# Audio tower on one core: dx and its low part on GpSimd instead of VectorE, the rounding of dx at a later group

### What does this kernel compute?

```
h = patches(x) @ W.T + pos                      # 16 sequences, 249 tokens, 128 channels
y = layernorm(h)
for i in range(2):                              # two scan layers, 16 states a channel
    dt = softplus(y @ Wdt[i] + bdt[i])
    Bm = y @ WB[i] + bB[i];  Cm = y @ WC[i] + bC[i]
    a  = exp(dt[..., None] * A[i])
    b  = (dt * y)[..., None] * Bm[:, :, None, :]
    hs = linear_scan(a, b)                      # hs[t] = a[t] * hs[t-1] + b[t]
    y  = relu(einsum('bldn,bln->bld', hs, Cm) + D_skip[i] * y) @ Wlin[i] + blin[i]
h = h + y @ Wdec + bdec
h = h + moe(layernorm(h))                       # 8 experts, the best two for each token
```

### Which lines change?

The two operations `step_times_y` (dx) and `low_dx` (dx_lo) of slots 0 to 14 go from VectorE to GpSimd; those ahead of slot 0 stay on VectorE. On GpSimd they stand right behind the C product of a pair of groups: in most slots dx behind that of groups 4 and 5, dx_lo behind that of groups 8 and 9. ScalarE's rounding moves from group 7 to group 11. In slots 0 and 2 all places are two groups later; slots 1 and 14 have places of their own (dx next to groups 6 and 7, dx_lo next to 10 and 11, rounding at 13). Both operations keep their shapes.

```
@@ places @@
             def project(o):
                 return dict(wdt=o, z=o + 1, abs=o + 2, wb=o + 3, exp=o + 3, b=o + 3, ln=o + 4, dt=o + 4, wc=o + 5, c=o + 5,
-                            dx=o + 5, dx_hi=o + 7, dx_lo=o + 7)
+                            dx=o + 4, dx_hi=o + 11, dx_lo=o + 8)
...
             if second or before_last:
...
-                          c=8, dx=7, dx_hi=10, dx_lo=9,
+                          c=8, dx=7, dx_hi=13, dx_lo=11,
@@ GpSimd @@
+            def step_times_y(x, layer):
+                pool.wait_ge(dt_done, x + 1)
+                if not early(x, 1):
+                    pool.wait_ge(dxlo_done, x)
+                nc.gpsimd.tensor_tensor(dx[:], dt[:], Y[layer][:], ALU.mult).then_inc(dx_done, 1)
+
+            def low_dx(x):
+                pool.wait_ge(hi_done, x + 1)
+                nc.gpsimd.tensor_tensor(dx_lo[:], dx[:], dx_hi[:].bitcast(f32), ALU.subtract).then_inc(dxlo_done, 1)
...
                     nc.gpsimd.tensor_tensor(hc_all[:, (i % 8) * TOK:(i % 8 + 2) * TOK].rearrange("p (g n) -> p g n", g=2),
                                             state_all[:, i % 4:i % 4 + 2, :], C[par][:].unsqueeze(1).to_broadcast([128, 2, TOK]),
                                             ALU.mult).then_inc(hc_done, 2)
+                    if project and at["dx"] in (i, i + 1):
+                        step_times_y(project[0], project[1])
+                    if project and at["dx_lo"] in (i, i + 1):
+                        low_dx(project[0])
                     for n in (i, i + 1):
                         if route[2] is not None and n in at["scatters"]:
@@ VectorE @@
                         if i == at["dt"]:
                             step(x)
-                        if i == at["dx"]:
-                            step_times_y(x, l)
-                        if i == at["dx_lo"]:
-                            low_dx(x)
```

### Where does the old version spend its time?

The page is one execution under the profiler, slowest core; times in us unless marked ns, Lnnn a source line. Parts: engine busy times, 40 slices in busy tenths (PEclk is TensorE's granted clock), DMA queues, the critical chain, the costliest instruction groups (busy, mean ns, idle before and its releaser), DMA issues. The chain is left out here.

```text
span 751.5 us, 12063 instructions
## 1 busy us (share of the span) xinstructions
PE 545.1 (73%) x2590; PEld 287.1 (38%) x2590; DVE 626.4 (83%) x1245; ACT 405.6 (54%) x818; POOL 470.5 (63%) x394
## 2 busy tenths in 40 slices
PE   3576766776877778777777777757569977999920
PEld 1121222223223223223222322213249867999920
DVE  2189999999999999999999999598837754777748
ACT  1454665675566666666666555443346644666610
POOL 0036556565588578668758857666845566777753
PEclk9965986998998798798699788756769999999965
DMA  9679377667475585756846748184012222221235
GB/s 252 202 191 218 105 181 181 165 172 190 118 198 149 151 210 138 182 150 153 206 121 186 188 127 201 52 209 101 19 43 61 68 67 67 66 64 57 63 130 211
DMA packets 70624, 105.38 MB, mean 140 GB/s; under 512 B 13849, under 2 KB 64926, under 8 KB 70336
## 3 DMA queue, kind: packets, MB, share of 16 engines
q1 hardware_dynamic: 60672, 91.53, 47.2%
q0 software_dynamic: 7616, 9.31, 4.5%
q10 hardware_dynamic: 2304, 4.20, 1.5%
HBM read 81.28 MB, written 15.98 MB: 129 GB/s over the span
## 5 line engine op out<-in xcount | busy, mean ns | idle before, releaser
L445 POOL TENSOR_TENSOR hc_all<-state_all,C 128x996 f32<-128x996 f32 x128 | 280.8, 2194 | 187.6 <-DVE state_all L945 159.1
L945 DVE TENSOR_TENSOR_SCAN state_all<-decay,psum 128x498 f32<-128x498 f32 x256 | 300.1, 1174 | 0.0
L1297 PE MATMUL psum<-S_dx,spreadr 128*128 128x498 f32 x256 | 160.8, 638 | 98.8 <-DVE state_all L945 91.7
L650 ACT ACTIVATE decay<-spreadt,acol 128x496 f32<-128x496 f32 x256 | 177.6, 705 | 74.0 <-DVE state_all L945 68.3
L924 DVE TENSOR_TENSOR psum<-psum,B 128x498 f32<-128x498 f32 x256 | 168.2, 662 | 18.9 <-PE psum L1297 18.2
L1297 PEld LDWEIGHTS psum<-S_dx,spreadr 128*128 128x128 f32 x256 | 55.9, 220 | 256.5 <-DVE state_all L945 199.5
L468 POOL DMA_INDIRECT results<-hT,goes_now x70 | 70.4, 1006 | 44.9 <-issue 22.3
L434 POOL DMA_INDIRECT queue<-staged,seats x64 | 83.3, 1302 | 23.9 <-issue 14.5
L1213 PE MATMUL psum<-hc_all,gath 128*32 128x498 f32 x512 | 85.6, 750 | 9.8 <-POOL hc_all L445 9.8
L1376 PE MATMUL psum<-hc_all 128*128 128x128 f32 x560 | 77.9, 283 | 11.9 <-DVE hc_all L1057 11.3
L1367 PE MATMUL psum<-hT,hc_all 128*128 128x128 f32 x560 | 78.6, 285 | 0.7 <-ACT hT L718 0.7
(11 more groups left out here) (169 smaller groups left out, 635.1 us busy)
## 6 DMA issues: line engine op xcount, KB each, us to landing
spreadt<-steps SPq DMA_DIRECT2D x256, 249.0 KB, 4.1
xg<-queue SPq DMA_DIRECT2D x70, 64.5 KB, 1.9
steps<-dt SPq DMA_DIRECT2D x16, 249.0 KB, 2.7
S_dx<-dx_hi SPq DMA_DIRECT2D x32, 124.5 KB, 3.8
S_dx<-dx_lo SPq DMA_DIRECT2D x32, 124.5 KB, 2.2
moe_all<-w_down SPq DMA_DIRECT2D x1, 2560.0 KB, 15.2
moe_all<-w_up SPq DMA_DIRECT2D x1, 2064.0 KB, 9.1
moe_all<-results SPq DMA_DIRECT2D x8, 256.0 KB, 6.8
```

The costliest lines, as they stand in the source:

```text
L445: nc.gpsimd.tensor_tensor(hc_all[:, (i % 8) * TOK:(i % 8 + 2) * TOK].rearrange("p (g n) -> p g n", g=2), state_all[:, i % 4:i % 4 + 2, :], ...
L650: nc.scalar.activation(decay[i % 4][:, :, 1:LENGTH], spreadt[i % AHEAD][:, :, 1:LENGTH], ACT.Exp, scale=acol[:, layer, group(i):group(i) + ...
L945: nc.vector.tensor_tensor_scan(state[i % 4], decay[i % 4][:].rearrange("p b t -> p (b t)"), bank(DX + i % 4), 0.0, ALU.mult, ALU.add).then ...
L1297: nc.tensor.matmul(bank(DX + i % 4), spreadr[:, g % 8, :], S_dx[par][:, g // 8, :], start=True, stop=True).then_inc(rep_dx, 1)
```

### How fast was the old version?

| | |
|---|---|
| median of three runs | 754.8 us (753.24 to 757.56) |
| profiled execution | 753.3 us, span 751.5 us |
| VectorE busy | 626.4 us, 83% of the span |
| TensorE busy | 545.1 us, 73% |
| GpSimd busy | 470.5 us, 63% |
| ScalarE busy | 405.6 us, 54% |

### Did it help?

Faster: a run takes 1.4% less time than it did.

The changed kernel takes 745.24 us (median of five runs, 740.88 to 748.63) against 754.8 us, also over five runs. The medians are 9.6 us apart. The ratio is 0.9863, 95% interval 0.984 to 0.9886, so by the ratio it is faster by 10.3 us (8.6 to 12.1 us). The profiled execution has a span of 741.0 us, after 751.5 us.

A forecast was written before the change was run, and what follows sets the result against it. The prediction took VectorE, working without a gap, to bound the kernel in the slots. From 754.8 us it took 17.1 us, added 2 us for GpSimd and 4 us for late spreads: 743.7 us, range 737 to 753.

The forecast's parts named there:

- The first term of the prediction: VectorE in slots 0 to 14: two moved operations of 0.57 us each leave, saving 15 x 1.14 = 17.1 us.
- The rival that ScalarE's saved wait made the gain: ScalarE in the slots: the gain comes from its 36.8 us wait for dx disappearing; no chance given.
- The give-back in slots 0, 1, 2 and 14: Next slot's spreads issued after dx_lo's copies: first decay 1 to 2 us too late, 4 us in all.
- The GpSimd term: Scans waiting on GpSimd's longer work, dx estimated at 1.07 us: 0.1 us a slot, 2 us in all.
- its greatest danger: Starts of all slots: spreads 2.5 us late, bursts landing later than 4.1 us; adds 20 us, 775 us; slower overall 0.13.

### Why was the prediction right, and which of its terms were off?

The main cause of the gain is that VectorE, which works almost without a gap through the 16 slots, lost two operations in 15 of them. Each had held it for 0.57 us, 17.1 us in all. Shown by a run: with everything as changed, and two products of the same size, whose result nobody reads, given to VectorE in each of these slots, the kernel took 764.25 us against 745.24 us, 19.0 us more. The first term of the prediction holds.

The rival that ScalarE's saved wait made the gain is refuted by the same run, which had that saving and was slower than the kernel before, and by a second one. With dx and dx_lo left on VectorE and only the rounding and dx_lo moved to late places, ScalarE's wait for dx fell from 36.8 to 0.9 us, and the kernel took 758.42 us against 754.78 us. This is as forecast: no scan had waited for ScalarE.

The give-back in slots 0, 1, 2 and 14 was forecast at 4 us. Moving dx_lo one pair of groups earlier in these four slots alone gave 741.23 us, 4.0 us less, though the runs of the two kernels overlap. The cause was right: the queue of SyncE works in order and issues the copies of dx_lo and then the next slot's spreads, so both come late. The place and the path were partly wrong. The forecast had the first decay come 1 to 2 us late. Two scans waited for a decay, 0.97 and 0.58 us. The larger part, 4.4 us at the ends of slots 0 and 2, was VectorE waiting for TensorE, which had itself waited 4.93 and 5.06 us for the copy of dx_lo and then ran at 1.2 GHz (granted clock 0.50). The loss shows in slots 0 to 2: they took 90.84 us, and 87.41 us with dx_lo earlier. Slot 14 did not gain from it (39.49 and 40.75 us). That 4 us was met is therefore partly luck.

The GpSimd term was mis-sized twice. dx was taken as half of a product of twice the width, 1.07 us, and measured 1.24 us. From 498 elements in 1.24 us and 996 in 2.13 us, about 0.35 us of an operation does not shrink with its width (an estimate from these two). Yet the price of 2 us for scans waiting on GpSimd was too high: they waited 0.4 us in all. One reason is that GpSimd's products became shorter: 29 of them had taken 2.40 to 2.43 us, each next to dx or dx_lo on VectorE, and now all in the trace take 2.15 us or less. The Trainium skill, GPSIMD Engine Reference, section 3.1, has a two-input operation of 2048 elements 1.96 times as long on GpSimd as on VectorE; this trace agrees, 1.239 to 0.646 us or 1.92 times.

The sum left out the rest. In the profiled executions slots 0 to 2 fell short of their 3.42 us by 3.7 us, slots 3 to 13 of their 12.54 us by 4.2 us, and slot 14 of its 1.14 us by 1.4 us. The forecast gave slots 3 to 13 nothing but their share of the GpSimd term. They hold 1.32 us of waiting for TensorE at the start of one slot with its clock at 1.2 GHz, further waits for TensorE of 0.2 to 0.6 us, 0.4 us for GpSimd, and in one compared slot of layer 1 0.18 us more in dt and 0.19 us in the products with B. That list was not tested piece by piece. Against it stood 2.6 us gained in slot 15 and outside the slots, which no term explains and which is within the spread of the runs, and the 1.6 us too many for GpSimd. So the predicted 743.7 us came close to 745.24 us partly by errors that cancelled.

The forecast had named as its greatest danger that spreads come too late in every slot, by 2.5 us, for 775 us. That did not come about. A spread did land later, 5.5 us after its issue and not 4.1 (medians), but in an ordinary slot the first decay was still 1.3 us ahead of its scan.

### What carries over to other kernels?

Count a move off the engine without gaps at its start-to-start time, not at its duration (0.57 against 0.64 us here), and then look for what the new place makes late: here a queue that works in order, whose next transfers stood behind the moved result. Price that slot by slot: slots 0 to 2 alone gave back 3.7 us here, more than all that they had been freed of. Follow every reader of the late data as well, here TensorE and not only ScalarE. More lead is not always better: dx_lo a pair of groups earlier in all slots took 746.08 us, in slots 0, 1, 2 and 14 alone 741.23 us.

### What did the runs show of the hardware?

An operation of VectorE with both inputs in SBUF and a product of GpSimd hold each other up, and the one that starts second pays. The changed kernel with 30 products given back to VectorE, whose result nobody reads, shows both orders. Where such an idle product started 0.21 to 0.23 us before GpSimd's product, it took 0.65 us and GpSimd's product took 2.40 to 2.43 us instead of 2.13. Four idle products started while GpSimd's product was running. They took 1.12, 1.21, 1.21 and 1.71 us, and each ended 0.52 to 0.55 us after GpSimd's product did. One of them:

```profile
91.99 2.14 POOL L456 TENSOR_TENSOR hc_all<-state_all,C 128x996 f32<-128x996 f32 x1 [0.71 <-DVE state_all L960]
93.44 1.21 DVE L969 TENSOR_TENSOR extra<-pos 128x498 f32<-128x498 f32 x1
```

GpSimd's product ends at 94.13 and the idle product at 94.65. The kernel before has the first order, with dx on VectorE from 388.39 to 389.03:

```profile
388.59 2.43 POOL L445 TENSOR_TENSOR hc_all<-state_all,C 128x996 f32<-128x996 f32 x1 [2.81 <-DVE state_all L945]
```

The Trainium skill, SBUF — State Buffer, section "Who interferes with whom", has such a pair contend for a shared port pair, the second one blocked until the first is done. The trace agrees in the order VectorE second: the end of its operation follows the end of GpSimd's. In the other order GpSimd's product grew by 0.3 us, while 0.44 us of dx were left when it started; why it grew by no more than that is not shown.

A shift of a few microseconds in TensorE's work can move the stretch at 1.2 GHz onto the start of a slot. After a stretch in which it was busy for 0.49 of 2 us, the granted clock fell to 0.50 for at least 6 us (276 to 282), and VectorE then waited 1.5 us for TensorE. This stood in four slots of that kernel; which slots it hits differs from kernel to kernel. Before the change slots 3 to 13 had no such wait over 0.2 us. That the clock brings the wait is argued from these figures; no run changed the clock alone.
